# Ten tables looked up by one-hot matmuls, all one-hots on VectorE, first table and ids in halves

## What was changed

The tenth table has 1250 rows, so 10 chunks; there are 82 one-hots instead of 72, and 16 gathered features in four units a tile instead of 17 in five. All one-hots are made on VectorE. Table 0 is loaded and split in two halves of four chunks. The ids are loaded by ScalarE's queue in two parts, before the shift constants, into a tile of 128 partitions whose unused rows VectorE zeroes; the spread contracts over all 128. Of the padding of `featT` GpSimd zeroes one half and VectorE the other, the latter ahead of the cast of the ids. The last tile's nine packs are issued five by GpSimd and four by SyncE, instead of three by each of three queues. The last layer's weights are broadcast to 128 columns. All four orders are new.

```diff
-MORE = [24]
+MORE = [24, 9]
...
-    CHUNKS_A = [1, 1, 1, 1, 1, 1, 1, 1, 1]
...
-    RA, RV = 3, 12
+    HALF = NR[0] // 2
+    splits = [(0, 0, HALF), (0, HALF, NR[0])] + [(q, 0, NR[q]) for q in range(1, LK)]
+    RV = 12
     RI = 3
+    HEAD = 16
...
-    POOL_PACKS, ACT_PACKS = 3, 3
+    POOL_PACKS, ACT_PACKS = 5, 0
...
-    PE_PLAN = steps("""i0 i1 i2 i3 i4 i5 s0 t0 s1 i6 i7 t1 s2 s3 i8 t2 s4 t3 t4 s5 s6 t5 s7 t6 s8 t7 g0 g1 t8 t9 g2 g3 g4
-        t10 g5 g6 t11 g7 a0 t12 a1 a2 a3 b0 t13 t14 b1 g8 g9 t15 g10 g11 c0 a4 t16 a5 a6 a7 t17 b2 b3 c1 a8
-        t18 t19 a9 a10 g12 g13 g14 g15 a11 b4 b5 c2 a12 a13 a14 a15 b6 b7 c3""")
-    ACT_PLAN = steps("""i0 i1 o1 i2 h0 i3 h1 o1 h2 o1 i4 e0 y0 h3 i5 k0 e1 y1 h4 o2 e2 i6 i7 h5 e3 y2 h6 o2 e4 i8 y3 y4 h7
...
-    DVE_PLAN = steps("""o10 l0 o1 l1 o4 l2 o9 l3 o6 l4 o10 l5 o4 l6 o10 l7 o3 l8 o6 z0 z1 z2 z3 z4 z5 z6 z7 a0 a1 b0 z8 z9
...
+    PE_PLAN = steps("""i0 i1 i2 s0 i3 i4 s1 i5 t0 t1 s2 i6 s3 i7 s4 t2 s5 t3 i8 i9 s6 t4 s7 t5 s8 t6 s9 g0 t7 g1 t8 g2 g3
+        t9 g4 t10 g5 g6 t11 g7 a0 a1 g8 t12 a2 a3 g9 g10 b0 b1 g11 c0 a4 t13 t14 a5 a6 a7 t15 b2 b3 g12 g13
+        g14 g15 c1 a8 a9 a10 a11 b4 b5 c2 a12 a13 a14 a15 b6 b7 c3""")
+    ACT_PLAN = steps("""h0 i0 i1 h1 i2 h2 i3 e0 h3 h4 i4 e1 h5 e2 h6 y0 i5 h7 e3 i6 h8 e4 k y1 y2 i7 i8 i9 y3 e5 h9 e6 y4 e7
...
+    DVE_PLAN = steps("""l0 o3 l1 o5 l2 o12 l3 o10 l4 l5 o15 l6 o9 l7 o6 l8 o11 l9 o4 l10 o7 z0 z1 z2 z3 z4 z5 z6 z7 a0 z8 a1
...
-        ids_rows = sb("ids_rows", [TABLES, B], INT32)
+        ids_rows = sb("ids_rows", [P, B], INT32)
...
-            sp.dma_start(ids_rows[:], ids_t).then_inc(ids_in, 16)
...
+            nc.gpsimd.memset(featT[:, 0:ZEROED_P, :, :, F:FS], 0.0).then_inc(pads_zeroed_p, 1)
...
                 nc.tensor.matmul(psL[q % 2][:].rearrange("p o b -> p (o b)"),
-                                 ident_r[0:TABLES, f - 1:f].to_broadcast([TABLES, P]), ids_r[:],
+                                 ident_r[:, row:row + 1].to_broadcast([P, P]), ids_r[:],
...
-                    done = nc.tensor.matmul(psL[t % 2][0:1, 3, :], w3[:, c:c + 1], h2[:, c, :],
+                    done = nc.tensor.matmul(psL[t % 2][:, 3, :], w3[:, c:c + 1].to_broadcast([P, P]), h2[:, c, :],
...
-            act.wait_ge(numbered, len(KINDS) + 1)
+            act.dma_start(ids_rows[0:HEAD], ids_t[0:HEAD]).then_inc(ids_in, 16)
+            act.dma_start(ids_rows[HEAD:2 * HEAD], ids_t[TABLES - HEAD:TABLES]).then_inc(ids_in, 16)
+            act.wait_ge(numbered, len(KINDS))
...
+            nc.vector.memset(ids_rows[2 * HEAD:P // 2], 0).then_inc(ids_zeroed, 1)
+            nc.vector.memset(ids_rows[P // 2:P], 0).then_inc(ids_zeroed, 1)
             dve.wait_ge(ident_made, 1)
             nc.vector.tensor_copy(ident_r[:], ident[:]).then_inc(ident_r_made, 1)
-            dve.wait_ge(ids_in, 16)
+            nc.vector.memset(featT[:, ZEROED_P:TILES, :, :, F:FS], 0.0).then_inc(pads_zeroed_v, 1)
+            dve.wait_ge(ids_zeroed, 2)
+            dve.wait_ge(ids_in, 32)
             nc.vector.tensor_copy(ids_r[:], ids_rows[:]).then_inc(ids_rounded, 1)
-
-            nc.vector.memset(featT[:, :, :, :, F:FS], 0.0).then_inc(pads_zeroed, 1)
```

More of the change, by code:

```diff
@@ L57, in dlrm_program, with chunks, split_by, ids_row @@
     WB, PB = 3, 3
-    CHUNKS_A = [1, 1, 1, 1, 1, 1, 1, 1, 1]
[L62 to L66, removed]
-    RA, RV = 3, 12
+    def chunks(q):
+        return sum(NR[:q])
+    HALF = NR[0] // 2
+    splits = [(0, 0, HALF), (0, HALF, NR[0])] + [(q, 0, NR[q]) for q in range(1, LK)]
+    def split_by(q, r=None):
+        return max(i for i, (t, a, b) in enumerate(splits) if t == q and (r is None or a <= r)) + 1
+    RV = 12
     RI = 3
+    HEAD = 16
+    def ids_row(f):
+        return f - 1 if f <= HEAD else 2 * HEAD - 1 - (TABLES - f)
     TU = 4
@@ L88, in dlrm_program @@
     WEIGHTS = 6
-    POOL_PACKS, ACT_PACKS = 3, 3
+    ZEROED_P = 2
+    POOL_PACKS, ACT_PACKS = 5, 0
     def steps(text):
         return [(w[0], int(w[1:] or 0)) for w in text.split()]
-    PE_PLAN = steps("""i0 i1 i2 i3 i4 i5 s0 t0 s1 i6 i7 t1 s2 s3 i8 t2 s4 t3 t4 s5 s6 t5 s7 t6 s8 t7 g0 g1 t8 t9 g2 g3 g4
-        t10 g5 g6 t11 g7 a0 t12 a1 a2 a3 b0 t13 t14 b1 g8 g9 t15 g10 g11 c0 a4 t16 a5 a6 a7 t17 b2 b3 c1 a8
-        t18 t19 a9 a10 g12 g13 g14 g15 a11 b4 b5 c2 a12 a13 a14 a15 b6 b7 c3""")
-    ACT_PLAN = steps("""i0 i1 o1 i2 h0 i3 h1 o1 h2 o1 i4 e0 y0 h3 i5 k0 e1 y1 h4 o2 e2 i6 i7 h5 e3 y2 h6 o2 e4 i8 y3 y4 h7
-        e5 h8 o1 e6 y5 o1 e7 y6 e8 y7 z0 z1 y8 y9 z2 z3 z4 y10 z5 z6 y11 z7 a0 y12 a1 b0 y13 y14 z8 z9 y15
-        z10 z11 c0 y16 a2 a3 y17 b1 a4 y18 y19 a5 z12 z13 z14 z15 p b2 c2 a6 a7 b3""")
-    DVE_PLAN = steps("""o10 l0 o1 l1 o4 l2 o9 l3 o6 l4 o10 l5 o4 l6 o10 l7 o3 l8 o6 z0 z1 z2 z3 z4 z5 z6 z7 a0 a1 b0 z8 z9
-        z10 z11 a2 a3 b1 c1 a4 z12 z13 z14 z15 a5 b2 a6 a7 b3 c3""")
-    SP_PLAN = steps("""w0 w1 w2 w3 k w4 w5 w6 w7 w8 m p0 p1 p2 p3""")
+    PE_PLAN = steps("""i0 i1 i2 s0 i3 i4 s1 i5 t0 t1 s2 i6 s3 i7 s4 t2 s5 t3 i8 i9 s6 t4 s7 t5 s8 t6 s9 g0 t7 g1 t8 g2 g3
+        t9 g4 t10 g5 g6 t11 g7 a0 a1 g8 t12 a2 a3 g9 g10 b0 b1 g11 c0 a4 t13 t14 a5 a6 a7 t15 b2 b3 g12 g13
+        g14 g15 c1 a8 a9 a10 a11 b4 b5 c2 a12 a13 a14 a15 b6 b7 c3""")
+    ACT_PLAN = steps("""h0 i0 i1 h1 i2 h2 i3 e0 h3 h4 i4 e1 h5 e2 h6 y0 i5 h7 e3 i6 h8 e4 k y1 y2 i7 i8 i9 y3 e5 h9 e6 y4 e7
+        h10 y5 e8 y6 e9 z0 y7 z1 z2 y8 z3 y9 z4 z5 y10 y11 z6 z7 a0 z8 a1 z9 y12 b0 z10 c0 y13 z11 a2 y14 a3
+        y15 z12 z13 z14 b1 z15 a4 a5 b2 c2 a6 a7 b3""")
+    DVE_PLAN = steps("""l0 o3 l1 o5 l2 o12 l3 o10 l4 l5 o15 l6 o9 l7 o6 l8 o11 l9 o4 l10 o7 z0 z1 z2 z3 z4 z5 z6 z7 a0 z8 a1
+        z9 b0 a2 z10 a3 z11 z12 z13 z14 b1 c1 z15 a4 a5 b2 a6 a7 b3 c3""")
+    SP_PLAN = steps("""w0 w1 k w2 w3 w4 w5 w6 w7 w8 w9 m p0 p1 p2 p3""")
     EARLY = sum(kind == "t" for kind, _ in PE_PLAN[:PE_PLAN.index(("g", 0))])
@@ L129, in dlrm_program @@
     assert in_order(PE_PLAN, "a") == list(range(N1 * TILES))
-    assert sum(in_order(ACT_PLAN, "o")) == chunks_a(LK) and sum(in_order(DVE_PLAN, "o")) == chunks_v(LK)
+    assert in_order(ACT_PLAN, "h") == in_order(DVE_PLAN, "l") == list(range(len(splits)))
+    assert sum(in_order(DVE_PLAN, "o")) == chunks(LK)
     ctx = ExitStack()
@@ L148, in dlrm_program @@
         minus_first = sb("minus_first", [P, len(KINDS)])
-        count_int = sb("count_int", [P, MR], INT32)
-        minus_count = sb("minus_count", [P, MR])
         feat = sb("feat", [P, FU, TU, D])
@@ L154, in dlrm_program @@
         lo = sb("lo", [Q, PB, MR, D], FP32R)
-        ids_rows = sb("ids_rows", [TABLES, B], INT32)
-        ids_r = sb("ids_r", [TABLES, B], FP32R)
+        ids_rows = sb("ids_rows", [P, B], INT32)
+        ids_r = sb("ids_r", [P, B], FP32R)
         ids_rel = sb("ids_rel", [P, RI, B])
-        distance = sb("distance", [Q, B])
-        onehot_a = sb("onehot_a", [Q, RA, B], FP32R)
-        onehot_v = sb("onehot_v", [Q, RV, B], FP32R)
+        onehot = sb("onehot", [Q, RV, B], FP32R)
         featT = sb("featT", [D, TILES, GROUPS, GS, FS])
@@ L182, in dlrm_program @@
         rows_in = [sem(f"rows_in_{k}") for k in range(U * TILES)]
+        first_half_in = sem("first_half_in")
         whole_in = [sem(f"whole_in_{i}") for i in range(WB)]
         ids_in = sem("ids_in")
+        ids_zeroed = sem("ids_zeroed")
         ids_rounded = sem("ids_rounded")
@@ L193, in dlrm_program @@
         minus_first_made = sem("minus_first_made")
-        minus_count_made = sem("minus_count_made")
-        pads_zeroed = sem("pads_zeroed")
+        pads_zeroed_p = sem("pads_zeroed_p")
+        pads_zeroed_v = sem("pads_zeroed_v")
         hi_made = sem("hi_made")
         lo_made = sem("lo_made")
[L198 to L202, removed]
+        onehot_made = sem("onehot_made")
+        onehot_used = sem("onehot_used")
         units_transposed = sem("units_transposed")
@@ L255, in load_table @@
                 if q >= WB:
-                    sp.wait_ge(lo_made, q - WB + 1)
+                    sp.wait_ge(lo_made, split_by(q - WB))
                 table = tables[by_lookup[q] - 1].rearrange("(q r) d -> q r d", r=NR[q])
-                sp.dma_start(whole[0:EVEN, q % WB, 0:NR[q]], table[0:EVEN]).then_inc(whole_in[q % WB], 16)
-                sp.dma_start(whole[EVEN:Q, q % WB, 0:NR[q]], table[EVEN:Q]).then_inc(whole_in[q % WB], 16)
+                for s, (t, a, b) in enumerate(splits):
+                    if t == q:
+                        done = first_half_in if s == 0 else whole_in[q % WB]
+                        sp.dma_start(whole[0:EVEN, q % WB, a:b], table[0:EVEN, a:b]).then_inc(done, 16)
+                        sp.dma_start(whole[EVEN:Q, q % WB, a:b], table[EVEN:Q, a:b]).then_inc(done, 16)
             WEIGHT_LOADS = [
@@ L300, in _ @@
                 nc.gpsimd.iota(first_int[:, i:i + 1], pattern=[[0, 1]], base=0, channel_multiplier=n).then_inc(numbered, 1)
-            nc.gpsimd.iota(count_int[:], pattern=[[1, MR]], base=0, channel_multiplier=0).then_inc(numbered, 1)
```

(56 more changed lines are left out.)

## The program it belongs to

```python
e = jnp.stack([tbl_0[ids[:, 0]], ..., tbl_25[ids[:, 25]]], axis=1)      # (512, 26, 128); tables of 1000 to 125000 rows
all_emb = jnp.concatenate([bottom[:, None, :], e], axis=1)              # (512, 27, 128)
gram = jnp.einsum('bfd,bgd->bfg', all_emb, all_emb)
z = gram[:, TRIU_I, TRIU_J]                                             # 351 pairs
h = jnp.concatenate([z, bottom], axis=1)                                # 479
h = jnp.maximum(h @ W_top1 + b_top1, 0.0)                               # 512
h = jnp.maximum(h @ W_top2 + b_top2, 0.0)                               # 256
y = h @ W_top3                                                          # (512, 1)
```

## The kernel as it stood

| | before |
|---|---|
| measured | 123.18 us median (123.16 to 125.72) |
| profiled execution | 124.24 us, span 122.4 us |
| TensorE busy | 103.5 us (85%) |
| VectorE busy | 54.5 us (45%) |
| ScalarE busy | 65.0 us (53%) |
| GpSimd busy | 73.6 us (60%), 71.1 of them in 68 gather issues |
| granted clock | 1.0 throughout |
| chain that ended last | gathers on GpSimd 41%, TensorE 29%, issue 14%, VectorE 5%, DMA 4% |

### Profiler output for the unedited kernel

The page is one execution under the profiler, slowest core; times in us unless marked ns, Lnnn a source line. Parts: engine busy times, 40 slices in busy tenths (PEclk is TensorE's granted clock), DMA queues, the critical chain, the costliest instruction groups (busy, mean ns, idle before and its releaser), DMA issues.

```text
span 122.4 us, 1913 instructions
## 1 busy us (share of the span) xinstructions
PE 103.5 (85%) x685; PEld 88.7 (72%) x685; DVE 54.5 (45%) x121; ACT 65.0 (53%) x115; POOL 73.6 (60%) x79
## 2 busy tenths in 40 slices
PE   0465999999999999967999869599996959994993
PEld 0213778687788888767999769498896659993890
DVE  0699596799899980004242312032510202361120
ACT  5399719999999986134544532424533142341111
POOL 2797788882487887778787877777787800005000
PEclk9999999999999999999999999999999999999999
DMA  3893997166189811212123323212132200002000
GB/s 47 244 261 92 252 268 218 43 206 191 27 264 330 203 43 52 55 46 70 43 70 84 79 70 80 72 44 63 48 99 69 66 23 0 0 5 59 6 0 1
DMA packets 7266, 11.91 MB, mean 97 GB/s; under 512 B 3389, under 2 KB 4343, under 8 KB 7258
## 3 DMA queue, kind: packets, MB, share of 16 engines
q1 hardware_dynamic: 4909, 7.17, 21.3%
q0 software_dynamic: 2272, 4.57, 14.4%
q10 hardware_dynamic: 77, 0.07, 0.2%
HBM read 11.01 MB, written 0.00 MB: 90 GB/s over the span
## 4 chain that ended last, share of the span: by engine, by line
POOL 41%; PE 29%; issue 14%; DVE 5%; DMA 4%; ACTq 3%; ACT 2%; SPq 0%
POOL feat L312 41%; PE psX L353 7%; PE psX L354 7%; PE psG L393 6%; PE psL L421 3%; ACTq L249 3%; DMA feat<-in_tbl,idx 2%; DMA ids_rows<-in_ids_t 2%; DVE onehot_v L586 2%; DVE featT L618 2%; PE psL L435 2%; PE psG L368 1%; PE psL L411 1%; PE psL L334 1%; ACT hi L485 1%
## 5 line engine op out<-in xcount | busy, mean ns | idle before, releaser
L312 POOL DMA_INDIRECT feat<-in_tbl,idx x68 | 71.1, 1046 | 25.6 <-issue 20.1
L393 PE MATMUL psG<-featT 128*123 128x108 f32 x256 | 28.6, 271 | 1.3 <-ACT featT L479 1.3
L393 PEld LDWEIGHTS psG<-featT 128*123 128x123 f32 x256 | 28.1, 188 | 1.5 <-ACT featT L479 1.5
L586 DVE TENSOR_SCALAR onehot_v<-ids_rel 125x512 fp32r<-125x512 f32 x63 | 25.2, 434 | 4.1 <-PE psX L354 3.7
L353 PE MATMUL psX<-onehot_v,hi 125*128 125x512 f32 x63 | 26.0, 412 | 0.0
L354 PE MATMUL psX<-onehot_v,lo 125*128 125x512 f32 x63 | 25.9, 411 | 0.0
L592 DVE COPY z<-psG 27x216 f32<-27x216 f32 x32 | 12.2, 382 | 29.4 <-PE psG L393 28.9
L479 ACT ACTIVATE featT<-psX 128x512 f32<-128x512 f32 (+1 forms) x21 | 17.5, 840 | 13.3 <-PE psX L354 6.7
L516 ACT ACTIVATE z<-psG 27x216 f32<-27x216 f32 x32 | 10.9, 340 | 18.6 <-PE psG L393 18.2
L353 PEld LDWEIGHTS psX<-onehot_v,hi 125*128 125x128 f32 x63 | 12.8, 203 | 2.9
L354 PEld LDWEIGHTS psX<-onehot_v,lo 125*128 125x128 f32 x63 | 12.7, 201 | 2.9
(11 more groups left out here) (35 smaller groups left out, 84.9 us busy)
## 6 DMA issues: line engine op xcount, KB each, us to landing
whole<-in_tbl SPq DMA_DIRECT2D x9, 448.0 KB
feat<-in_tbl,idx POOLq DMA_INDIRECT x68, 2.7
w1z<-in_w_pairs SPq DMA_DIRECT2D x1, 768.0 KB
w<-in_W SPq DMA_DIRECT2D x1, 512.0 KB
whole<-in_tbl SPq DMA_DIRECT2D x9, 52.0 KB
bottomT<-in_bottom_t SPq DMA_DIRECT2D x1, 256.0 KB, 4.5
w1b<-in_w_bottom SPq DMA_DIRECT2D x1, 256.0 KB
zT<-z SPq DMA_DIRECT2D x3, 39.0 KB
```

Of the source, the lines that this page charges most:

```text
L312: nc.gpsimd.indirect_dma_start(feat[:, k % FU, i, :], None, tables[f - 1], bass.IndirectOffsetOnAxis(idx[:, t, f - 1:f], 0)).then_inc(rows ...
L393: done = nc.tensor.matmul(psG[n % 2][0:FS * (GS - 1) + F, g // GB, (g % GB) * GS * F:(g % GB + 1) * GS * F], later, four[:, :, 0:F], start ...
L586: nc.vector.tensor_scalar(onehot_v[:, k % RV, :], ids_rel[0:Q, q % RI], float(r), None, ALU.is_equal).then_inc(onehot_v_made, 1)
```

## Measured

New time over old: 0.9587, so faster.

The kernel takes 118.23 us in the median (117.51 to 119.05, 10 runs) against 123.34 us before (10 runs, the three of the front among them): the ratio is 0.9587, 95% interval 0.9551 to 0.9623, so 4.1% or 5.1 us less. All ratios leave out the executions that lie over 1.5% above the fastest of their kernel.

A forecast was written before the change was run, and what follows sets the result against it. Bound: what TensorE waits for in the opening, then a nearly full TensorE, then gathered rows. Span 122.4 + 2.2 - 1.5 - 5.4 = 117.7, plus 0.8 gives 118.5, rounded down to 118.4 us; range 116.0 to 121.3.

The forecast's parts named there:

- The first look-up starts at 7.0, 4.4 us earlier: Opening: with five spreads and other work removed ahead of it, TensorE's first look-up matmul starts at 7.0, 4.4 us earlier.
- The first gram comes at 55.4, 2.2 us later: End of the look-ups: added TensorE work and stalls move the first gram from 53.2 to about 55.4, 2.2 us later.
- The twenty matmuls: Look-up stage: twenty look-up matmuls added behind the first one, 0.22 to 0.23 us apart, cost 4.5 us.
- The four further id spreads in the stream: Look-up stage: four spreads placed in TensorE's stream behind the first look-up cost 1.2 us.
- 0.5 us had been set aside: Look-up stage: stalls of a fuller VectorE, with 82 one-hots and the splits, cost 0.5 us before the first gram.
- one transposed unit more: Ahead of the first gram: TensorE transposes one unit more there, costing 0.4 us.
- The last gather comes at 87 to 90: GpSimd's gathers: the last comes around 87 to 90 instead of 97, while TensorE needs it at about 93.
- 13 transposes fewer behind the first gram, 1.5 us: Behind the first gram: the tenth table leaves 13 transposes fewer for TensorE, saving 1.5 us.
- The 5.4 us of TensorE's waits for gathered rows nearly all go: Behind the first gram: TensorE's 5.4 us of waits for gathered rows nearly all go; the sum takes off 5.4.
- The packs and the end give zero: End: last packs hide under more layer work, but GpSimd issues five of them; net zero.
- The strongest rival, VectorE unable to feed the look-ups: Look-ups: one-hots take 0.45 us, first gram slips to about 60, kernel takes 123.5 us; no separate chance, slower 0.04.

## Looking back

### Why the prediction was right, and which of its terms were mis-sized

The main cause: GpSimd gathers the rows of the other features one after another, without a pause of its own choice, and the end of the kernel hangs on that stream. The change takes four gathers out of 68 and a wait of 3.8 us for a buffer out of the stream, and the last gather is issued at 89.23 us instead of 97.21. With four gathers more taken away and nothing else made lighter, the kernel went from 118.23 to 114.95 us. The clock does not explain it, since the runs of the kernel after with a mean granted clock of 1.00 took 118.2 us in the median too. With TensorE's order alone made smoother around the one long wait for rows it took 118.49 us, the same. The wait for a buffer went with the tenth table: with four units a tile instead of five, the buffer of the third unit is needed three gathers later. With nine tables and the old orders behind the look-ups GpSimd still waited 2.3 us there, though the third unit was transposed at 29.8 us, as after (29.9).

The stream is not all of it. That kernel of nine tables, with the rest of the change, was still 2.4% faster than the kernel before, though its last gather came only 1.5 us earlier (95.71). How its gain divides between the stream, the packs and the opening was not separated.

Not all of the 8.0 us reach the end. From the issue of the last gather to the end it is 25.2 us before and 28.5 after, since TensorE has more of its work left there and lost 2.4 us to a halved clock. In the profiled execution TensorE is the bound from the third unit of the third tile on (66.9 us). Without the halved clock it would come to the last unit's rows at about 91.0 and they land at about 91.8 (estimates from its start there at 93.37, the 2.4 us, and 89.23 + 2.5 us). So after the change the two engines are nearly level, with GpSimd a little behind.

- *The first look-up starts at 7.0, 4.4 us earlier.* It started at 6.90 instead of 11.42. The early first half, the early ids and the postponed id spreads did what was said, though three spreads were moved away from in front of it (six before, three after) and not five. The early start is worth little by itself: with the opening taken back and all else kept the kernel took 119.17 us, 0.9 more, and the two intervals just overlap. In the trace of that kernel it comes through by way of GpSimd, whose fourth unit waits 2.47 us for the first to be transposed.
- *The first gram comes at 55.4, 2.2 us later.* It came at 53.95, 0.8 later. The twenty matmuls cost what was said (0.23 us apart, 4.5 us). The four further id spreads in the stream cost 0.9 instead of 1.2 us, and VectorE never starved TensorE, for which 0.5 us had been set aside: its last one-hot was done 3.6 us before the last look-up matmul. The 0.4 us for "one transposed unit more" was a miscount: the new order has seven units ahead of the first gram, the old one eight. And the slow stretch at the start was shorter: look-up matmuls stood 0.43 us apart from 6.9 to 11.3 us after, from 11.4 to 17.1 before. Two waits for rows ahead of the first gram, 0.8 us together, were new and in no term.
- *The last gather comes at 87 to 90.* 89.23. In the look-up stage most gathers were 1.39 to 1.47 us apart, behind it 1.25.
- *13 transposes fewer behind the first gram, 1.5 us.* Another miscount: four are saved in the whole kernel and three behind the first gram (39 before, 36 after), 0.11 us each, 0.3 us.
- *The 5.4 us of TensorE's waits for gathered rows nearly all go.* This is the step whose reasoning failed: 2.7 us stayed behind the first gram, all before the third unit of the third tile, so the term was 2.7 and not 5.4. I had compared only the last gather with the time at which TensorE needs it (93), and there it was in time; the unit in the middle, wanted at 64.2 and issued until 65.2, was not looked at. With that unit and the next moved later in TensorE's order the waits were spread over four places (3.3 us, 1.4 of them for rows), with no gain.
- *The packs and the end give zero.* They gave about 1.6 us: the stretch behind the last grams grew by 1.5 us while 3.1 us of layer work moved into it. Before, ScalarE spent 3.1 us on issuing three packs while the last layer of tile 2 waited 1.8 us for it. Putting ScalarE's three issues back into the kernel after made TensorE wait 3.05 us, and the fastest of ten runs took 120.83 us, the median 123.55. Moving the packs alone in the kernel before brought nothing (ratio 1.0027, 0.9977 to 1.0077): the packs' landing stands right behind, and a 1.40 us wait for it was followed by a lower clock. So the gain seems to need both, the moved issues and the layer work that fills the time until they land; the layer work was not moved alone. The 0.9 us wait for packs of the first tile went too.

By stretches the spans differ so: first gram 0.8 later, the middle (up to the last four gram groups) 6.9 shorter, the tail behind them 1.5 longer, together 4.6 of the 4.7 us. In the middle 3.1 us are moved work, 2.7 the waits for rows, 0.9 the wait for packs, 0.3 the transposes, and 2.4 were lost again to a halved clock in that execution. That leaves 2.3 us. Ten waits, for rows and packs, have become one, and each hides a little more: six layer matmuls are listed 0.83 us long, but the next matmul follows after 0.67 where nothing waits, so 0.16 us ahead of each wait count as busy. For nine waits that is 1.4 us, an estimate; the other 0.9 us stay open. Savings forecast too large (the waits for rows, the transposes) and savings forecast too small (the opening, the packs, the small gaps) cancel, and this is why 118.4 stands beside a measured 118.23: the direction and the mechanism (fewer gathers, an earlier end of the stream) were right, but that the number comes so close is luck.

So of the 4.1%, 1.7 points hang on the tenth table with its orders, and 2.4 on the rest. What table and orders are worth apart was not tried.

The strongest rival, VectorE unable to feed the look-ups, did not occur: its one-hots took 0.35 to 0.36 us each in the runs of 9 to 15 of them (0.35 to 0.39 in runs of ten before), and TensorE never waited for one. In the other direction something slows GpSimd: most gathers are 0.14 to 0.22 us further apart while VectorE makes one-hots. The Trainium skill, "SBUF — State Buffer", section "Who interferes with whom", says that VectorE's `tensor_scalar` can enter a mode that uses the port pair it shares with GpSimd. The wider spacing agrees with that, but all the table loads run in the same stretch, so the cause was not separated.

### What to carry to other kernels

Where a serial producer (here the gather stream) feeds many consumers, compare its time with the consumer's for every unit and not for the last alone: the wait may sit in the middle, and moving it in the consumer's order only spreads it. Ask for each engine what a single fewer instruction of it would do; a kernel whose TensorE is 90% busy still gained 3.3 us from four gathers fewer. The issue of a DMA held its engine for 0.5 us (GpSimd, packs) to about 1 us (ScalarE, packs) here, so it should not stand ahead of a step that the chain needs. In the kernel before moving the issues gained nothing, as TensorE then waited 1.40 us for the packs to land.

### What the hardware showed

In the profiled execution after, TensorE waited 2.70 us and then ran at half its clock, 1.2 instead of 2.4 GHz, for more than 5 us of dense matmuls (us, busy and matmuls, granted clock, DMA share, GB/s):

```profile
62.00:64.00 2.00, 2.00 (x20) 1.00 0.28 66
...
66.90:68.00 1.10, 1.07 (x6) 0.50 0.32 83
...
74.00:76.00 2.00, 2.00 (x21) 1.00 0.22 53
```

In the kernel with the opening taken back a wait of 2.25 us in the same place was followed by the full clock:

```profile
67.00:69.10 2.10, 0.00 (x0) 1.00 0.30 83
69.10:72.00 2.90, 2.87 (x27) 1.00 0.34 88
```

Other waits: behind 2.5 us in the kernel with ScalarE's packs put back the clock stayed at 1.00, while behind its later wait of 3.05 us it was 0.57 from 108 to 112 us, and behind 1.40 us in the kernel before with only the packs moved it was 0.86 over the last 12.4 us, with six layer matmuls listed 1.49 us long instead of 0.83. So the length of the wait alone does not tell whether the clock falls. In the profiled execution the fall cost 2.4 us of matmul time (6.01 against 3.59 us for 32 gram matmuls), but the execution was only 1.3 us over its kernel's median, and five of the ten runs with a mean granted clock of 0.985 took 118.5 us in the median, the five at 1.00 118.2, with ranges that overlap. So little of the lost clock reaches the end in most runs; what takes it up was not traced.

The Trainium skill, "TensorE: Matmul & The Clock Gate", section "What's actually happening", says that the throttled clock is the default and activity releases it; the fall behind the wait of 2.70 us agrees. At the start of the kernel after the look-up matmuls stood 0.43 us apart for 4.4 us, and 0.23 later, though the granted clock is shown as 1.00 there, so the spacing tells more than the column.
